# Cross-attention and quantised feed-forward on eight cores: half of the key weights loaded ahead of a token tile, key products placed between the token transposes, the first query product regrouped by terms

## The chip, the cores and the metric

The program runs on one Trainium2 chip, on all 8 of its NeuronCores, with no traffic between cores. Every core works on 512 tokens of its own and reads the same weights from HBM; the four cores of a batch also read the same context. A core has TensorE (PE; weight loads are counted apart as PEld), VectorE (DVE), ScalarE (ACT), GpSimd (POOL) and SyncE (SP), which issues the loads and stores. The metric is the device time in microseconds (us) of the slowest core.

## The reference

Two residual blocks follow each other on `x` (2 x 2048 x 512, fp32): cross-attention over 128 context rows with 16 heads of width 32, and a feed-forward product whose two operands are first rounded, per block of 32, to a six-bit grid.

```python
x = x + _L0_xattn_ref(_layernorm(x), ctx, ctx, mask, W_Q, W_K, W_V, W_O)
x = x + _L0_ffn_ref(_layernorm(x), weight, bias)

def _L0_xattn_ref(query, key, value, mask, W_Q, W_K, W_V, W_O):
    Q, K, V = split_heads(query @ W_Q), split_heads(key @ W_K), split_heads(value @ W_V)
    scores = jnp.einsum('bhqd,bhkd->bhqk', Q, K) / jnp.sqrt(jnp.float32(D_K))
    attn = jax.nn.softmax(jnp.where(m, -jnp.inf, scores), axis=-1)
    return merged(jnp.einsum('bhqk,bhkd->bhqd', attn, V)) @ W_O

def _L0_ffn_ref(x, weight, bias):          # xd, wd: both rounded to the grid, per block of 32
    return xd @ wd.T + bias
```

## The kernel before

A core's 512 tokens are four token tiles of 128 x 512. All engines' programs are written out by hand, one straight list per engine; semaphores tie them together, no scheduler reorders anything. What an engine does next is what stands next in its list, and if that waits, all behind it waits too.

The part around the change is the first fifth of the program.

- SP issues the loads, in one queue, in this order: token tile 0, the context, token tiles 1 and 2, the first half of the key weights (`wk_raw`, 512 KB), token tile 3, the second half, and then the query weights `wq_raw` (256 + 256 + 512 KB) and the other weights. In the trace the four token tiles are all named `x` (`x<-in_x`).
- DVE makes each tile's layer norm: statistics (line 623, `stats<-x`), variance (lines 614 and 619), then, after POOL has raised the variance to -1/2 (`rstd`), the normalised tile `xn` (line 630). Its list goes: statistics of tiles 0 and 1, `xn` of tile 0, **statistics of tile 2, `xn` of tile 1**, variance of tile 2, low part of transposed tile 0, `xn` of tile 2, statistics of tile 3, low part of tile 1, `xn` of tile 3, low parts of tiles 2 and 3.
- PE transposes each normalised tile (`xT(i)`, line 870, `scores<-ident,xn`: four instructions), ACT rounds the transposed tile to a high part `xnT_hi`, DVE subtracts for the low part `xnT_lo`. The query weights are cut the same way into `wq_hi` (ACT) and `wq_lo` (DVE, then POOL), so that a product of fp32 numbers is three products: high by high, low by high, high by low.
- The key product is four column chunks of 128 (line 923, `bank<-ctxT,wk_raw`). Each is four matmuls, in the trace eight instructions since a plain fp32 matmul is recorded as two. Chunks 0 and 1 need the first half of `wk_raw`, chunks 2 and 3 the second.
- `keep_warm(n)` (line 884) issues n matmuls on a tile of ones whose result nobody reads.
- `queries(c, k)` (line 939) makes the three products of column chunk `c`, contraction chunk `k`; twelve matmuls of 128x512 make one query chunk. Chunk 0 stands behind the key product and waits for all four low parts and for the low part of the query weights.

PE's first query matmul is called the query start below. Behind it come the other query chunks, head maxima, scores, softmax, the output projection and the feed-forward, none of which the change touches.

Of the kernel before, what the change touches and what calls it, by code (L numbers as in the profile page):

```python
# [31 lines left out]
def attention_ffn(nc, x, ctx, mask, w_q, w_k, w_v, w_o, w_f, bias, out):  # L32
# [7 lines left out]
    TILES = TOK // P  # L40
    KC = D // P
# [17 lines left out]
    def col(c):  # L59
        return slice(c * P, (c + 1) * P)  # L60

    with ExitStack() as es:
        def sb(name, shape, dt=F32):
            return es.enter_context(nc.sbuf_tensor(name, shape, dt))
# [9 lines left out]
        wq = [sb(f"wq_{s}", [P, KC, D], F32R) for s in ("hi", "lo")]  # L74
# [35 lines left out]
        xnT = [sb(f"xnT_{s}", [P, KC, TOK], F32R) for s in ("hi", "lo")]  # L110
# [32 lines left out]
        bank_q = bank[2:4]  # L143
# [7 lines left out]
        bank_warm = bank[7]  # L151
# [80 lines left out]
        wq_hi = sem("wq_hi")  # L232
        wq_lo = [sem(f"wq_lo{i}") for i in range(2)]
# [8 lines left out]
        xnT_hi = sem("xnT_hi")  # L242
        xnT_lo = sem("xnT_lo")
        q_full = sem("q_full")
        q_hi = sem("q_hi")
        q_lo = sem("q_lo")
# [45 lines left out]
        @block.sync  # L292
        def _(sp):
            def load_tokens(i):
                sp.dma_start(x1[:, i, :], x_tile[i]).then_inc(x_in[i], 16)

            def load_keys(h):
                sp.dma_start(wk_raw[:, :, half(h)], by_k(w_k)[:, :, half(h)]).then_inc(wk_in[h], 16)

            load_tokens(0)  # L300
            sp.dma_start(ctx_sb[:], ctx).then_inc(ctx_in, 16)
            load_tokens(1)
            load_tokens(2)
            load_keys(0)
            load_tokens(3)
            load_keys(1)
            for p in range(2):
                sp.dma_start(wq_raw[:, two(p), half(0)], by_k(w_q)[:, two(p), half(0)]).then_inc(wq_in[p], 16)
            sp.dma_start(wq_raw[:, :, half(1)], by_k(w_q)[:, :, half(1)]).then_inc(wq_in[2], 16)
            sp.dma_start(wf_raw[:], by_k(w_f)).then_inc(wf_in, 16)  # L310
            sp.dma_start(wv_raw[:], by_k(w_v)).then_inc(wv_in, 16)
            sp.dma_start(wo_raw[:], by_k(w_o)).then_inc(wo_in, 16)
            sp.dma_start(bias_rows[:], bias.rearrange("(o n) -> o n", o=1).to_broadcast([P, D])).then_inc(bias_in, 16)

            for n, (i, columns, _) in enumerate(out_parts):
                sp.wait_ge(o_ready, n + 1)
                sp.dma_start(out_tile[i][:, columns], x1[:, i, columns]).then_inc(stored, 16)
            sp.wait_ge(stored, 16 * len(out_parts))
# [548 lines left out]
        def _(pe):  # L867
# [13 lines left out]
            def keep_warm(n, spare):  # L881

                for _ in range(n):
                    nc.tensor.matmul(spare[:, 0:P], warm_tile[:], warm_tile[:], start=True, stop=True)  # L884

            def xT(i):

                pe.wait_ge(xn_ready, i + 1)
                if i == 3:
                    pe.wait_ge(mask_step, 3)  # L890
                transpose_chunks(bank_xT[i], xn[:, i, :]).then_inc(xT_full, 1)
# [6 lines left out]
                             stop=True).then_inc(mask_col_full, 1)  # L898
            nc.tensor.matmul(bank_mask[:, 0:P], ones_raw[0:1, :], m_row[:], start=True,
                             stop=True).then_inc(spread_mask_full, 1)  # L900
# [5 lines left out]
                             stop=True).then_inc(before_full, 1)  # L906
# [3 lines left out]
            for k in range(KC):  # L910
                last = nc.tensor.matmul(bank_ctx[:, col(k)], ctx_sb[:, col(k)], pick[:], start=True, stop=True)
            last.then_inc(ctxT_full, 1)
            keep_warm(1, bank_warm)
            xT(0)
            keep_warm(2, bank_warm)
            xT(1)
            pe.wait_ge(ctxT_ready, 1)
            for c in range(KC):
                if c in (1, 2):
                    xT(c + 1)  # L920
                pe.wait_ge(wk_in[c // 2], 16)
                for k in range(KC):
                    last = nc.tensor.matmul(bank_k[:, col(c)], wk_raw[:, k, col(c)], ctxT[:, k, :], start=k == 0,  # L923
                                            stop=k == KC - 1)
            last.then_inc(k_full, 1)

            def queries(c, k):

                if c == 0 and k in (0, 2):
                    pe.wait_ge(wq_lo[0], k // 2 + 1)  # L930
                if k == 0:
                    if c >= 2:
                        pe.wait_ge(wq_lo[1], c - 1)
                    if c == 0:
                        pe.wait_ge(xnT_lo, TILES)
                    if c >= 2:
                        pe.wait_ge(q_lo, c - 1)
                for n, (a, b) in enumerate(((0, 0), (0, 1), (1, 0))):
                    last = nc.tensor.matmul(bank_q[c % 2], wq[a][:, k, col(c)], xnT[b][:, k, :],  # L939
                                            start=k == 0 and n == 0, stop=k == KC - 1 and n == 2)  # L940
                if k == KC - 1:
                    last.then_inc(q_full, 1)
# [147 lines left out]
                    done.then_inc(ff_full, 1)  # L1090


            for k in range(KC):
                queries(0, k)
            for c in range(1, KC):
                queries(c, 0)
                queries(c, 1)
# [87 lines left out]
```

## Time and profile before

| | us |
|---|---|
| median of 3 timed runs (lowest to highest) | 86.35 (86.25 to 86.86) |
| the profiled execution's own time | 86.16 |
| its span on the slowest core, core 7 | 84.5 |
| spans of the 8 cores | 83.6 to 84.5 |
| PE busy on that core | 77.6 (92%) |
| DVE, POOL, ACT busy | 62.0, 45.7, 37.6 |

The span runs from the first to the last instruction of a core, and the time is 1.7 us more than the longest span. PE is busy in nearly all of it, but that is a share over stages with different limits: in the first 17 us PE mostly passes the time that tokens take to come in and be normalised, partly with matmuls on the tile of ones. All times in rows are microseconds from the span's start of the core named.

### The profile page before, as it was taken

The page shows a single profiled execution, that of the slowest core. Times are in us where ns is not written, and L with a number is a line of the kernel's source. Part 1 is how long each engine was busy: PE and PEld are TensorE (multiplying, and loading weights), DVE is VectorE, ACT ScalarE, POOL GpSimd, SP SyncE. Part 2 cuts the span into 40 slices and gives each one's busy share as a digit, 9 for nine tenths or more (in the row PEclk, how much of TensorE's full clock was granted, in tenths as well). Part 3 has the DMA queues.
Part 4 walks back from the last instruction along what each step waited for, and adds up shares of the span by engine and source line. Part 5 has one row for each costly group of instructions (what it writes and reads, how often), then busy time and mean ns, then how long its engine had stood idle before and what let it go on. Part 6 is the DMA issues. An engine that isn't in the chain of part 4 may idle for free.

```text
span 84.5 us, 1458 instructions; the slowest of 8 cores (83.6 to 84.5 us)
## 1 busy us (share of the span) xinstructions
PE 77.6 (92%) x532; PEld 57.6 (68%) x532; DVE 62.0 (73%) x138; ACT 37.6 (45%) x58; POOL 45.7 (54%) x65
## 2 busy tenths in 40 slices
PE   4998899899998998999999997999999989999970
PEld 4796899888885883546373744456888866787760
DVE  1365998696989995996756989953799999706840
ACT  3302222962034049755998785242255366051100
POOL 6502322079982609998054057341017978999920
PEclk9999999999999999999999999999999999999999
DMA  1969999998993000000000000000000000001252
GB/s 31 270 120 288 274 318 364 373 312 249 336 242 51 12 0 0 0 0 0 8 0 0 0 0 8 0 0 0 0 0 4 4 8 0 0 0 78 104 221 94
DMA packets 5305, 7.96 MB, mean 94 GB/s; under 512 B 306, under 2 KB 2610, under 8 KB 5298
## 3 DMA queue, kind: packets, MB, share of 16 engines
q1 hardware_dynamic: 5296, 7.87, 31.9%
q8 instruction: 4, 0.07, 0.3%
q14 instruction: 3, 0.02, 0.1%
q10 hardware_dynamic: 2, 0.00, 0.0%
HBM read 6.82 MB, written 1.05 MB: 93 GB/s over the span
## 4 chain that ended last, share of the span: by engine, by line
PE 51%; DVE 13%; ACT 9%; POOL 9%; DMA 7%; issue 5%; POOLq 2%; SPq 1%; DVEq 0%
PE scores L877 10%; PE scores L939 9%; DMA x<-in_x 7%; PE scores L988 4%; PE bank L870 4%; PE scores L870 3%; PE bank L973 3%; POOL xnT_lo L429 3%; PE bank L923 3%; PE scores L1087 3%; PE bank L1087 3%; ACT wv_raw L536 3%; PE bank L1019 2%; POOL x L458 2%; PE bank L957 2%
## 5 line engine op out<-in xcount | busy, mean ns | idle before, releaser
L704 DVE TENSOR_REDUCE row_max<-bank 128x4 f32<-128x512 f32 x16 | 9.9, 667 | 0.0
L347 POOL TENSOR_TENSOR rstd<-veps,mhalf 128x1 f32<-128x1 f32 x8 | 4.4, 550 | 7.7 <-DVE veps L619 7.7
L957 PE MATMUL bank<-k_diag,q 128*128 128x512 f32 x16 | 7.4, 484 | 0.3 <-DVE row_max L704 0.3
L396 POOL TENSOR_TENSOR wf_raw<-grid,scl 128x512 f32<-128x512 fp8e4 x4 | 4.1, 1047 | 6.4 <-ACT grid L504 6.4
L385 POOL TENSOR_TENSOR ratio<-wq_raw,rscl 128x512 f32<-128x512 f32 x4 | 4.2, 1049 | 5.7 <-DVE rscl L721 5.7
L429 POOL TENSOR_TENSOR xnT_lo<-xn,xnT_hi 128x512 fp32r<-128x512 f32 x3 | 3.8, 1283 | 6.1 <-DVE xnT_hi L768 3.2
L877 PE MATMUL scores<-wo_hi,xnT_hi 128*128 128x512 f32 x16 | 6.7, 419 | 0.2 <-issue 0.2
L939 PE MATMUL scores<-xnT_hi,wq_hi 128*128 128x512 f32 x16 | 6.4, 402 | 0.2 <-DVE wq_lo L610 0.2
L359 POOL TENSOR_TENSOR k_diag<-k,head_rows 128x512 fp32r<-128x512 f32 x4 | 4.2, 1051 | 4.1 <-ACT k L484 4.1
L884 PE MATMUL bank<-warm_tile 128*128 128x128 f32 x18 | 5.3, 447 | 1.1 <-DVE warm_tile L633 1.1
L939 PE MATMUL scores<-xnT_lo,wq_hi 128*128 128x512 f32 x16 | 6.3, 396 | 0.0
L877 PE MATMUL scores<-wo_lo,xnT_hi 128*128 128x512 f32 x16 | 6.3, 395 | 0.0
L939 PE MATMUL scores<-xnT_hi,wq_lo 128*128 128x512 f32 x16 | 6.3, 394 | 0.0
L877 PE MATMUL scores<-wo_hi,xnT_lo 128*128 128x512 f32 x16 | 6.3, 393 | 0.0
L1087 PE MATMUL bank<-wf_hi,k_diag 128*128 128x512 f32 x16 | 5.5, 412 | 0.4 <-ACT k_diag L484 0.2
L1087 PE MATMUL scores<-wf_hi,k_diag 128*128 128x256 f32 (+1 forms) x24 | 5.8, 328 | 0.1
L504 ACT ACTIVATE grid<-ratio 128x512 fp8e4<-128x512 f32 x8 | 5.0, 624 | 1.4 <-POOL ratio L385 1.4
L747 DVE RECIPROCAL ctx_sb<-bank 128x128 f32<-128x128 f32 x4 | 3.8, 958 | 2.0 <-PE bank L1019 2.0
L484 ACT ACTIVATE k_diag<-bank 128x512 fp32r<-128x512 f32 x4 | 2.4, 598 | 6.5 <-PE bank L870 6.5
L884 PEld LDWEIGHTS bank<-warm_tile 128*128 128x128 f32 x18 | 4.4, 328 | 1.3 <-DVE warm_tile L633 1.1
L385 POOL TENSOR_TENSOR ratio<-wf_raw,rscl 128x512 f32<-128x512 f32 x4 | 4.2, 1051 | 1.8 <-DVE rscl L721 1.8
L458 POOL TENSOR_TENSOR x<-x,bias_rows 128x512 f32<-128x512 f32 x4 | 5.1, 1296 | 0.0
(125 smaller groups left out, 203.4 us busy)
## 6 DMA issues: line engine op xcount, KB each, us to landing
x<-in_x SPq DMA_DIRECT2D x4, 256.0 KB, 5.7
wk_raw<-in_L_xattn_W_K SPq DMA_DIRECT2D x2, 512.0 KB, 8.7
wf_raw<-in_L_ffn_weight SPq DMA_DIRECT2D x1, 1024.0 KB, 11.7
wv_raw<-in_L_xattn_W_V SPq DMA_DIRECT2D x1, 1024.0 KB, 12.1
wo_raw<-in_L_xattn_W_O SPq DMA_DIRECT2D x1, 1024.0 KB, 14.2
out_x<-x SPq DMA_DIRECT2D x3, 256.0 KB, 2.1
wq_raw<-in_L_xattn_W_Q SPq DMA_DIRECT2D x2, 256.0 KB, 9.4
wq_raw<-in_L_xattn_W_Q SPq DMA_DIRECT2D x1, 512.0 KB, 9.7
```

The source lines that it names most:

```text
L347: nc.gpsimd.tensor_tensor(rstd[at], veps[at], mhalf[:], ALU.pow).then_inc(rstd_ready, 1)
L385: nc.gpsimd.tensor_tensor(blocks(ratio[:, m % 2, :]), blocks(src), per_block(rscl[:, m, :]), ALU.mult).then_inc(ratio_ready, 1)
L429: nc.gpsimd.tensor_tensor(attnT[1][:, c, :], attn[:, c, :], attnT[0][:, c, :].bitcast(F32), ALU.subtract).then_inc(attnT_lo[0], 1)
L458: nc.gpsimd.tensor_tensor(x1[:, i, :], x1[:, i, :], bias_rows[:], ALU.add).then_inc(bias_added, 1)
L504: nc.scalar.activation(grid[:, m % 2, :], ratio[:, m % 2, :], ACT.Copy, bias=-TIE, saturate=False).then_inc(grid_ready, 1)
L704: nc.vector.tensor_reduce(row_max[:, i, c // 2, c % 2:P:DH], bank_mx[n % 3].rearrange("p (h k) -> p h k", k=P), AX_X, ALU.max).then_inc(mx ...
L870: last = nc.tensor.transpose(dst[:, col(k)], src[:, col(k)], ident[:])
L877: done = nc.tensor.matmul(dst, lhs(a, k), rhs(c, k), start=first and n == 0, stop=last and n == len(terms) - 1)
L884: nc.tensor.matmul(spare[:, 0:P], warm_tile[:], warm_tile[:], start=True, stop=True)
L939: last = nc.tensor.matmul(bank_q[c % 2], wq[a][:, k, col(c)], xnT[b][:, k, :], start=k == 0 and n == 0, stop=k == KC - 1 and n == 2)
L957: nc.tensor.matmul(bank_mx[n % 3], q2[:, 0, c, col(i)], k_diag[:, c, :, :].rearrange("p h k -> p (h k)"), start=True, stop=True).then_inc( ...
L1087: done = nc.tensor.matmul(ff[:, columns], xdT[part][i % 2][:, k, :], wf[c][:, k, columns], start=part == 0 and k == 0 and c == 0, stop=par ...
```

## The change

Three edits, all in the stage before the query start and in the first query chunk.

- SP issues the first half of the key weights ahead of token tile 2.
- PE's list: the two idle matmuls between the transposes of tiles 0 and 1 are gone. Key chunk 0 now stands between the transposes of tiles 0 and 1, chunk 1 between those of tiles 1 and 2, chunk 2 between those of tiles 2 and 3, and chunk 3 after that of tile 3. Only chunk 3 is left behind the last transpose, where chunks 2 and 3 were.
- The first query chunk is made in three rounds of four matmuls: high by high over all of the contraction, then high tokens by low weights, then low tokens by high weights. The first round waits for all four high token parts, for three of the four low parts and for the first high part of the query weights; the low parts of the weights and the fourth low token part are waited for only ahead of the rounds that read them.

```diff
             load_tokens(0)
             sp.dma_start(ctx_sb[:], ctx).then_inc(ctx_in, 16)
             load_tokens(1)
+            load_keys(0)
             load_tokens(2)
-            load_keys(0)
             load_tokens(3)
             load_keys(1)
...
             keep_warm(1, bank_warm)
             xT(0)
-            keep_warm(2, bank_warm)
-            xT(1)
             pe.wait_ge(ctxT_ready, 1)
             for c in range(KC):
                 if c in (1, 2):
-                    xT(c + 1)
+                    xT(c)
+                if c == 3:
+                    xT(3)
                 pe.wait_ge(wk_in[c // 2], 16)
...
+            def first_queries():
+
+                for part, (a, b) in enumerate(((0, 0), (1, 0), (0, 1))):
+                    for k in range(KC):
+                        if part == 0:
+                            if k == 0:
+                                pe.wait_ge(xnT_hi, TILES)
+                                pe.wait_ge(xnT_lo, TILES - 1)
+                            if k in (0, 2):
+                                pe.wait_ge(wq_hi, k // 2 + 1)
+                        if part == 1 and k in (0, 2):
+                            pe.wait_ge(wq_lo[0], k // 2 + 1)
+                        if part == 2 and k == 0:
+                            pe.wait_ge(xnT_lo, TILES)
+                        last = nc.tensor.matmul(bank_q[0], wq[a][:, k, col(0)], xnT[b][:, k, :],
+                                                start=part == 0 and k == 0, stop=part == 2 and k == KC - 1)
+                last.then_inc(q_full, 1)
...
-            for k in range(KC):
-                queries(0, k)
+            first_queries()
             for c in range(1, KC):
                 queries(c, 0)
```

SP's queue, first loads of the program; `wk_raw` is a half of the key weights, `x` a token tile, 128x512 a whole one. A line with - is the kernel before's, one with + the changed kernel's.

```order
 L295 DMA x<-in_x 128x512
 L301 DMA ctx_sb<-in_ctx 128x512
+L295 DMA x<-in_x 128x512
+L298 DMA wk_raw<-in_L_xattn_W_K 128x4x256
 L295 DMA x<-in_x 128x512 x2
-L298 DMA wk_raw<-in_L_xattn_W_K 128x4x256
-L295 DMA x<-in_x 128x512
 L298 DMA wk_raw<-in_L_xattn_W_K 128x4x256
```

The half of the key weights has moved ahead of one token tile; all other loads keep their places.

PE from the idle matmul ahead of the first transpose to the query start, in the kernel before (`scores<-ident,xn` is a token transpose, `bank<-ctxT,wk_raw` a key chunk):

```order
L884 MATMUL bank<-warm_tile 128x128
L870 MATMUL scores<-ident,xn 128x128 x4
L884 MATMUL bank<-warm_tile 128x128 x2
L870 MATMUL scores<-ident,xn 128x128 x4
L923 MATMUL bank<-ctxT,wk_raw 128x128 x4
L870 MATMUL scores<-ident,xn 128x128 x4
L923 MATMUL bank<-ctxT,wk_raw 128x128 x4
L870 MATMUL scores<-ident,xn 128x128 x4
L923 MATMUL bank<-ctxT,wk_raw 128x128 x8
L939 MATMUL scores<-xnT_hi,wq_hi 128x512
L939 MATMUL scores<-xnT_lo,wq_hi 128x512
L939 MATMUL scores<-xnT_hi,wq_lo 128x512
```

The same stretch of PE in the changed kernel:

```order
L884 MATMUL bank<-warm_tile 128x128
L870 MATMUL scores<-ident,xn 128x128 x4
L923 MATMUL bank<-ctxT,wk_raw 128x128 x4
L870 MATMUL scores<-ident,xn 128x128 x4
L923 MATMUL bank<-ctxT,wk_raw 128x128 x4
L870 MATMUL scores<-ident,xn 128x128 x4
L923 MATMUL bank<-ctxT,wk_raw 128x128 x4
L870 MATMUL scores<-ident,xn 128x128 x4
L923 MATMUL bank<-ctxT,wk_raw 128x128 x4
L941 MATMUL scores<-xnT_hi,wq_hi 128x512 x4
L941 MATMUL scores<-xnT_hi,wq_lo 128x512 x4
L941 MATMUL scores<-xnT_lo,wq_hi 128x512 x4
```

Each key chunk has moved one transpose up, the two idle matmuls are gone, and the query terms stand by kind instead of by contraction chunk. DVE's, ACT's and POOL's lists are the same in both kernels.

## Rows read from the trace of the kernel before

**Rows 1.** Head of the profile page.

```profile
span 84.5 us, 1458 instructions; the slowest of 8 cores (83.6 to 84.5 us)
```

**Rows 2.** Spans of the cores, two of the eight.

```profile
core 0: 83.6 us, clock 1.000
...
core 7: 84.5 us, clock 0.999
```

**Rows 3.** Timeline of PE on core 0 at the query start (start, duration, instruction).

```profile
15.96 0.50 PE L939 MATMUL scores<-xnT_hi,wq_hi 128*128 128x512 f32 x1 [0.23 <-DVE wq_lo L610]
```

**Rows 4.** Timeline of PE on core 7, from the first transpose to the query start.

```profile
8.66 1.11 PE L870 MATMUL scores<-ident,xn 128*128 128x128 f32 x4 [0.60 <-DVE xn L630]
9.57 1.06 PE L884 MATMUL bank<-warm_tile 128*128 128x128 f32 x4
10.42 1.06 PE L870 MATMUL scores<-ident,xn 128*128 128x128 f32 x4
11.28 1.72 PE L923 MATMUL bank<-ctxT,wk_raw 128*128 128x128 f32 x8
12.84 0.60 PE L870 MATMUL scores<-ident,xn 128*128 128x128 f32 x4
...
14.17 0.60 PE L870 MATMUL scores<-ident,xn 128*128 128x128 f32 x4
14.61 1.95 PE L923 MATMUL bank<-ctxT,wk_raw 128*128 128x128 f32 x16
16.78 0.51 PE L939 MATMUL scores<-xnT_hi,wq_hi 128*128 128x512 f32 x1 [0.23 <-DVE wq_lo L610]
```

**Rows 5.** Timeline of DVE on core 7, 7 to 21 us.

```profile
7.46 0.69 DVE L623 BATCH_NORM_STATS2 stats<-x 128x6 f32<-128x512 f32 x1 [1.01 <-DMA x<-in_x]
8.07 0.53 DVE L630 TENSOR_SCALAR xn<-x,mv,rstd 128x512 f32<-128x512 f32 x1
...
8.80 0.68 DVE L623 BATCH_NORM_STATS2 stats<-x 128x6 f32<-128x512 f32 x1
9.55 0.55 DVE L630 TENSOR_SCALAR xn<-x,mv,rstd 128x512 f32<-128x512 f32 x1
...
13.27 0.55 DVE L630 TENSOR_SCALAR xn<-x,mv,rstd 128x512 f32<-128x512 f32 x1
...
15.43 0.69 DVE L610 TENSOR_TENSOR xnT_lo<-scores,xnT_hi 128x512 fp32r<-128x512 f32 x1 [0.64 <-ACT xnT_hi L484]
16.04 1.28 DVE L610 TENSOR_TENSOR wq_lo<-wq_raw,wq_hi 128x512 fp32r<-128x512 f32 x2
...
20.52 0.69 DVE L610 TENSOR_TENSOR q<-scores,q 128x512 fp32r<-128x512 f32 x1 [0.75 <-ACT q L484]
```

**Rows 6.** Timeline of ACT on core 7, 14 to 17 us.

```profile
14.80 0.60 ACT L484 ACTIVATE xnT_hi<-scores 128x512 fp32r<-128x512 f32 x1 [0.73 <-PE scores L870]
15.30 1.14 ACT L484 ACTIVATE wq_hi<-wq_raw 128x512 fp32r<-128x512 f32 x2
```

**Rows 7.** Chain that ended last, core 7: the first two query chunks.

```profile
16.78 4.48 PE scores L939 x18
```

**Rows 8.** Token tile 2, core 7: its load's issue (2.2 us), and us to landing.

```profile
L295 SPq DMA_DIRECT2D x<-in_x x1: 429/429/429, 2.2 to 2.2; - x1
DMA to landing us min/median/max: 5.7/5.7/5.7
```

**Rows 9.** Timeline of SP on core 7: first half of the key weights.

```profile
2.64 0.43 SPq L298 DMA_DIRECT2D wk_raw<-in_L_xattn_W_K  x1
```

**Rows 10.** That half's us to landing, core 7.

```profile
DMA to landing us min/median/max: 8.2/8.2/8.2
```

**Rows 11.** The same on core 4, issued at 2.6 us.

```profile
DMA to landing us min/median/max: 7.8/7.8/7.8
```

**Rows 12.** Windows of core 7; last columns: granted PE clock, DMA share, GB/s.

```profile
7.90:10.84 2.94, 2.33 (x11) 2.18 (x11) 2.73 (x9) 0.96 (x2) 0.94 (x2) 1.00 0.90 270
...
13.00:15.00 2.00, 2.00 (x21) 2.00 (x19) 1.45 (x3) 0.79 (x2) 0.24 (x1) 1.00 1.07 389
```

More of the change, by code:

```diff
@@ L925, in _ @@
             last.then_inc(k_full, 1)
-            def queries(c, k):
[L929 to L937, printed above, removed]
+            def first_queries():
[14 more added lines that the diff above has]
+                last.then_inc(q_full, 1)
+            def queries(c, k):
+                if k == 0 and c >= 2:
+                    pe.wait_ge(wq_lo[1], c - 1)
+                    pe.wait_ge(q_lo, c - 1)
                 for n, (a, b) in enumerate(((0, 0), (0, 1), (1, 0))):
```

## The prediction

> **What bounds the kernel now.** I read the head of the page and the spans of the cores first, then PE's timeline up to the query start, then the engines that PE waits for there, and last the loads. The span is 84.5 us on core 7 and 83.6 us on core 0 [rows 1, 2]. Core 0 begins its first query matmul at 15.96 us [rows 3], core 7 at 16.78 us [rows 4]. From there to the end core 0 takes 83.6 - 15.96 = 67.6 us and core 7 takes 84.5 - 16.78 = 67.7 us. So the rest of the program runs the same whatever came before, and what the query start loses or gains is lost or gained in the end, microsecond for microsecond. The time is made by the core whose query start is last; everything below is worked out on core 7.
>
> Up to the query start three chains meet on that core.
>
> - DVE: the statistics of tile 2 begin at 8.80 us, `xn` of tile 1 at 9.55, `xn` of tile 3 at 13.27 and lasts 0.55 [rows 5]. That one ends at 13.82, and PE begins the last transpose at 14.17 [rows 4]: PE came late there, by 0.35 us, because it was still at the key product.
> - PE worked at its lower clock level early on: eight pieces of a key chunk take 1.72 us at 11.28 and sixteen take 1.95 us at 14.61 [rows 4]. The granted clock that the windows print is 1.00 in both stretches [rows 12], so the level, 1.2 or 2.4 GHz, is read from the durations: the first is the lower, the second the upper.
> - Behind the last transpose: two key chunks to 16.56 us, ACT's high part of tile 3 from 14.80 and the high parts of the query weights from 15.30 [rows 6], DVE's low part of tile 3 from 15.43 and of the query weights from 16.04 [rows 5]. PE's wait of 0.23 us ends on that last one [rows 4]. From the start of the last transpose to the query start it is 16.78 - 14.17 = 2.61 us.
>
> **The change part by part.**
>
> The rounds and the key chunk moved up (a gain). With one key chunk behind the last transpose PE is through 0.44 + 0.98 = 1.4 us after that transpose began (four starts of 0.11 us, 14.17 to 14.61, and half of the 1.95 us of sixteen pieces [rows 4]). What is late next is the high parts: ACT starts tile 3's 14.80 - 14.17 = 0.63 us after the transpose, goes on to the query weights 15.30 - 14.80 = 0.50 us later, and the first of their two pieces takes 1.14 / 2, about 0.6 [rows 6], so that with a few hundredths for the semaphore the first round starts 1.8 us after the transpose. The later rounds are covered: eighteen query matmuls take 4.48 us [rows 7], 0.25 each, so round two begins at 1.8 + 1.0 = 2.8. DVE has the first low part of the weights at 16.04 + 0.64 - 14.17 = 2.5 and the second at 16.04 + 1.28 - 14.17 = 3.15 [rows 5]; they are wanted at 2.8 and 3.3. Round three wants what came before these. The cover is thin, 0.15 us at the second; what it falls short would be waited for one to one. The twelve matmuls cost 3.0 us in either order. So this part takes 2.61 - 1.8 = 0.8 us out. At its other end the first query chunk then is ready 0.8 us earlier against DVE, which now sits idle 0.75 us ahead of its subtraction [rows 5]: that idle time is used up, no more.
>
> The two idle matmuls removed: nothing by themselves. In their place stands key chunk 0, twice as long, and PE waits for the tokens anyway.
>
> The load moved (a loss). Token tile 2 is issued at 2.2 us and lands 5.7 us later, at 7.9 [rows 8]. The half of the key weights is issued at 2.64 [rows 9] and lands 8.2 us later, at 10.84 [rows 10]. In the changed queue the same bytes stand ahead of the tile's end as stood ahead of the half's end, so I put the tile at 10.84 us and the keys ahead of it. The bounds: the 512 KB took 2.94 us behind the tile, a stretch that moved 270 GB/s [rows 12], and at the fastest rate that the rows show, 389 GB/s [rows 12], they would take 1.35 us and the tile would land at 7.9 + 1.35 = 9.25. I take the first, as it is read off at the very place in the queue; 389 is read from later in it. The Trainium skill ("DMA: Bandwidth & Descriptors", section "Queues, rings and completion order") says that on each DMA engine a queue's descriptors are taken in ring order, which speaks against this move: tokens then wait for weights that nobody needs yet. The same page (section "Specifications") gives 435 GB/s as the ceiling of the fabric; by an estimate from that, 512 KB are 1.2 us, the tile lands at 9.1 and the query start comes at 15.8 us, the other sign. No stretch quoted here reaches that rate.
>
> What waits for it: DVE holds the statistics of tile 2 in its list ahead of `xn` of tile 1, so this `xn`, though its tile landed at 7.4 us [rows 5], is held as well, and behind it everything up to `xn` of tile 3. On PE the transpose of tile 1, the key chunks and all later transposes stand behind that. From the landing: `xn` of tile 1 begins 8.07 - 7.46 = 0.61 us after the statistics do, as it did for tile 0; from there to `xn` of tile 3 it is 13.27 - 9.55 = 3.72; that one lasts 0.55 [rows 5]; PE starts 8.66 - 8.60 = 0.06 after an `xn` has ended [rows 4, 5]. Sum 0.61 + 3.72 + 0.55 + 0.06 = 4.94 us from landing to last transpose, and with 1.8 to the query start 6.74. On PE key chunks and transposes fit in between at the upper level, as each transpose with its chunk is 1.4 us. The other loads keep their places in the queue.
>
> The sum: 10.84 + 6.74 = 17.58 us against 16.78, so **0.8 us later**. Of the 2.0 us by which the statistics of tile 2 slip (8.80 to 10.84) 0.35 was PE's own lateness, 0.14 the wait ahead of `xn` of tile 1 (0.75 us from the statistics to it now, 0.61 then), 0.8 comes back behind the last transpose, and the rest is the loss. Made against the profiled execution, 86.16 + 0.8 = 86.96 us; the median of the runs shown, 86.35, is 0.2 above that execution, so the forecast is **87.2 us**. On core 4 the half landed at 2.6 + 7.8 = 10.4 us [rows 11], by which its query start is 17.1: the second latest is only half a microsecond better, and the slowest of 8 draws decides.
>
> **The rivals.**
>
> - The keys run fast (not slower). If the half takes 1.35 us instead of 2.94, the tile lands at 9.25 on core 7, the query start is 9.25 + 6.74 = 16.0, and 0.8 us are gained: 85.4 by the profiled time, 85.6 by the median. It decides at a landing of 16.78 - 6.74 = 10.04 us: any earlier and the change doesn't lose. For it: 389 GB/s at 13 us, and the page's ceiling named above. Against it: 270 GB/s in the stretch itself, and that the other cores gain less: core 0, which starts its queries at 15.96 us now [rows 3], needs its tile by 15.96 - 6.74 = 9.2 us merely to stay where it is, so that another core becomes the last. This case is 85.6 to 86.2.
> - The low clock lasts (slower by more). On core 7 PE sat idle for 0.60 us ahead of the first transpose [rows 4] and then worked without a gap, and the upper level came only in the key chunk that began at 11.28. With the change there are idle stretches where there was none: at the lower level chunk 0 ends near 9.7 + 1.7 = 11.4, and the transpose of tile 1 can't start before 10.84 + 0.61 + 0.55 + 0.06 = 12.06. If on some core the upper level then doesn't come until about 16 us, PE is the bound: transposes at 0.85 (10.42 to 11.28) and chunks at 1.7 [rows 4] from 12.06 on put two transposes and a chunk to 15.5, chunk 2 to 16.7, and the query start at 16.7 + 1.8 = 18.5. That is 1.7 us later than now, 88.1 by the median, and up to 89 if the first query chunk is at the lower level too.
> - The move does nothing: the tile lands near 8 us all the same, as if the DMA engines took it past the keys. Then only the gain of 0.8 and most of PE's 0.35 remain: 85.2. Against it: the tile's landing now is half a microsecond behind that of tile 1 [rows 5, 8], like a queue in order.
>
> **How the numbers follow.** The tile behind the keys, 87.2 us with its own range 86.7 to 87.7: 0.53. Low clock on the slowest core, 87.8 to 89: 0.23. Fast keys, 85.6 to 86.2: 0.17. No effect of the move: 0.07. 1% is 0.86 us, about what a measurement of this kernel can tell from no change; slower means over 87.2, faster under 85.5. The likeliest case lies with its middle on that bound and gives half to each side, 0.27 and 0.26. Slower: 0.27 + 0.23 = 0.50. Faster: the last case, 0.07. Same: 0.43. The range 86.0 to 88.6 leaves out the last case, the better half of the fast keys and the tail of the low clock.
>
> **What the changed profile would show.** Statistics of tile 2 on DVE waiting for a load and beginning between 10 and 11 us on the slowest core: the loss. A last transpose 4.9 us behind that. A query start 1.8 us behind the last transpose, with the wait ahead of it on ACT's high parts: the gain. From there 67.7 us to the end as before. Key chunks of 1.7 us later than 14 us would be the low clock. The prediction is wrong if the tile lands before 10 us on every core, or if DVE's low parts keep the rounds waiting.

## The result and the profile after

| | before | changed |
|---|---|---|
| median of 22 runs each (us) | 86.40 | 87.19 |
| lowest to highest | 85.82 to 88.35 | 86.63 to 90.20 |
| ratio, 95% interval | | 1.0073 [1.0045, 1.0100] |

The changed kernel is 0.8 us slower, 0.7% by the ratio and 0.9% by the medians. The profiled execution of the changed kernel is one of its long ones (89.17 us), which count in the medians here and below but not in the ratios. In it two cores, 3 and 5, are late, for reasons told below; the rows are therefore first those of core 7, which is not.

The head of its page and the spans of three cores:

```profile
span 87.5 us, 1450 instructions; the slowest of 8 cores (84.1 to 87.5 us)
...
core 3: 87.5 us, clock 1.000
...
core 5: 86.4 us, clock 0.980
...
core 7: 84.9 us, clock 1.000
```

The load of token tile 2 on core 7 (issue at 2.6 us, then us to landing), which answers to [rows 8]:

```profile
L295 SPq DMA_DIRECT2D x<-in_x x1: 502/502/502, 2.6 to 2.6; - x1
...
DMA to landing us min/median/max: 7.4/7.4/7.4
```

It landed at 10.0 us; before, tile 2 was there at 7.9 on the core shown. DVE's timeline on core 7, which answers to [rows 5]:

```profile
10.03 0.69 DVE L623 BATCH_NORM_STATS2 stats<-x 128x6 f32<-128x512 f32 x1 [1.40 <-DMA x<-in_x]
10.64 0.53 DVE L630 TENSOR_SCALAR xn<-x,mv,rstd 128x512 f32<-128x512 f32 x1
...
14.33 0.55 DVE L630 TENSOR_SCALAR xn<-x,mv,rstd 128x512 f32<-128x512 f32 x1
...
16.86 1.28 DVE L610 TENSOR_TENSOR wq_lo<-wq_raw,wq_hi 128x512 fp32r<-128x512 f32 x2
```

DVE now sits idle 1.40 us for the tile, tile 1 is normalised only behind that, and tile 3 at 14.33. PE on the same core, which answers to [rows 4]:

```profile
8.46 1.06 PE L870 MATMUL scores<-ident,xn 128*128 128x128 f32 x4
9.48 1.61 PE L923 MATMUL bank<-ctxT,wk_raw 128*128 128x128 f32 x8
11.23 0.66 PE L870 MATMUL scores<-ident,xn 128*128 128x128 f32 x4
...
14.93 0.66 PE L870 MATMUL scores<-ident,xn 128*128 128x128 f32 x4 [0.67 <-DVE xn L630]
15.42 1.06 PE L923 MATMUL bank<-ctxT,wk_raw 128*128 128x128 f32 x8
16.88 1.18 PE L941 MATMUL scores<-xnT_hi,wq_hi 128*128 128x512 f32 x4 [0.40 <-ACT wq_hi L484]
```

The last transpose waits for DVE, then one key chunk follows, and the query start waits 0.40 us for ACT's high part of the query weights, no longer for DVE's low one. From the tile's landing (the start of its statistics) to the query start it is 16.88 - 10.03 = 6.85 us, from the last transpose 16.88 - 14.93 = 1.95, and to the end 84.9 - 16.88 = 68.0. On seven of the eight cores the first of these distances is 6.85 to 6.92 us; only core 3 has more.

On core 5 the tile came late, and the keys ahead of it too. Its DVE, its PE, and windows of it whose third column from the end is the granted clock:

```profile
11.81 0.69 DVE L623 BATCH_NORM_STATS2 stats<-x 128x6 f32<-128x512 f32 x1 [3.19 <-DMA x<-in_x]
```

```profile
8.40 0.66 PE L870 MATMUL scores<-ident,xn 128*128 128x128 f32 x4
11.27 2.05 PE L923 MATMUL bank<-ctxT,wk_raw 128*128 128x128 f32 x8 [2.21 <-DMA wk_raw<-in_L_xattn_W_K]
13.11 1.06 PE L870 MATMUL scores<-ident,xn 128*128 128x128 f32 x4
...
16.72 0.66 PE L870 MATMUL scores<-ident,xn 128*128 128x128 f32 x4
17.21 1.06 PE L923 MATMUL bank<-ctxT,wk_raw 128*128 128x128 f32 x8
18.67 0.71 PE L941 MATMUL scores<-xnT_hi,wq_hi 128*128 128x512 f32 x2 [0.40 <-ACT wq_hi L484]
```

```profile
8.00:11.00 3.00, 0.94 (x7) 0.52 (x5) 0.59 (x3) 1.19 (x2) 0.55 (x1) 1.00 0.85 267
11.30:14.50 3.20, 3.20 (x15) 3.20 (x16) 2.59 (x7) 0.29 (x1) 0.55 (x1) 0.50 0.80 278
15.00:18.00 3.00, 2.93 (x27) 2.74 (x26) 2.12 (x6) 1.19 (x3) 0.55 (x1) 1.00 1.07 388
```

PE had already worked at the upper level, 2.4 GHz; it then sat idle 2.21 us for the first half of the keys, and key chunk 0 and what followed ran at 0.50, 1.2 GHz: 2.05 us for a chunk instead of 1.06. That cost this core nothing. By the last transpose the level was up again, DVE's normalised tile 3 ended at 16.66 us, PE began 0.06 us behind it, and the query start lies 18.67 - 11.81 = 6.86 us behind the tile, as on core 7. Core 5 is late by its tile alone.

Core 3, the slowest, has a late tile and a late clock. Its DVE and PE:

```profile
11.97 0.69 DVE L623 BATCH_NORM_STATS2 stats<-x 128x6 f32<-128x512 f32 x1 [3.74 <-DMA x<-in_x]
...
16.27 0.55 DVE L630 TENSOR_SCALAR xn<-x,mv,rstd 128x512 f32<-128x512 f32 x1
```

```profile
11.42 2.05 PE L923 MATMUL bank<-ctxT,wk_raw 128*128 128x128 f32 x8 [1.84 <-DMA wk_raw<-in_L_xattn_W_K]
...
14.11 1.92 PE L923 MATMUL bank<-ctxT,wk_raw 128*128 128x128 f32 x8
...
17.85 0.60 PE L870 MATMUL scores<-ident,xn 128*128 128x128 f32 x4
...
19.74 0.48 PE L941 MATMUL scores<-xnT_hi,wq_hi 128*128 128x512 f32 x1 [0.40 <-ACT wq_hi L484]
```

Here the printed clock is 1.00 throughout, but the durations, 2.05 and 1.92 us for a key chunk, are those of the lower level, which this core left only at about 17 us. PE was the bound: the normalised tile 3 ended at 16.82, and the last transpose began at 17.85. The query start is 19.74 - 11.97 = 7.77 us behind the tile. So of the 2.86 us by which core 3 starts its queries behind core 7, 1.94 are the later tile and 0.92 the clock.

### The profile page after: what moved, and what is told of

Read it like the earlier page. It is cut to its first block, busy times and chain, and to the rows that moved or that the text cites. A ratio compares the mean times of both kernels' runs of the same rounds, so it can differ in the third digit from the quotient of the medians.

```text
span 87.5 us, 1450 instructions; the slowest of 8 cores (84.1 to 87.5 us)
## 1 busy us (share of the span) xinstructions
PE 79.1 (90%) x528; PEld 58.2 (67%) x528; DVE 62.3 (71%) x138; ACT 37.5 (43%) x58; POOL 45.8 (52%) x65
## 4 chain that ended last, share of the span: by engine, by line
PE 51%; DMA 10%; ACT 10%; DVE 8%; POOL 7%; issue 7%; POOLq 1%; SPq 1%; DVEq 0%
DMA wk_raw<-in_L_xattn_W_K 10%; PE scores L877 10%; PE scores L951 6%; PE bank L923 6%; PE scores L1000 4%; PE scores L941 3%; PE bank L870 3%; PE bank L985 3%; PE bank L969 3%; POOL xnT_lo L429 3%; PE scores L1099 2%; PE scores L870 2%; PE bank L1099 2%; ACT wv_raw L536 2%; PE bank L1031 2%
## 5 line engine op out<-in xcount | busy, mean ns | idle before, releaser
L923 PE MATMUL bank<-ctxT,wk_raw 128*128 128x128 f32 x32 | 6.4, 364 | 1.8 <-DMA wk_raw<-in_L_xattn_W_K 1.8
L923 PEld LDWEIGHTS bank<-ctxT,wk_raw 128*128 128x128 f32 x32 | 5.9, 277 | 2.2 <-issue 2.2
L484 ACT ACTIVATE xnT_hi<-scores 128x512 fp32r<-128x512 f32 x4 | 2.4, 597 | 7.8 <-PE scores L870 7.8
L623 DVE BATCH_NORM_STATS2 stats<-x 128x6 f32<-128x512 f32 x4 | 2.8, 690 | 4.1 <-DMA x<-in_x 4.1
L884 PE MATMUL bank<-warm_tile 128*128 128x128 f32 x14 | 4.3, 454 | 1.1 <-DVE warm_tile L633 1.1
L969 PEld LDWEIGHTS bank<-k_diag,q 128*128 128x128 f32 x16 | 3.0, 188 | 3.0 <-DVE row_max L704 1.3
```

The costliest lines, as they stand in the source:

```text
L484: nc.scalar.activation(dst, src, ACT.Copy, scale=scale).then_inc(ready, 1)
L969: nc.tensor.matmul(bank_mx[n % 3], q2[:, 0, c, col(i)], k_diag[:, c, :, :].rearrange("p h k -> p (h k)"), start=True, stop=True).then_inc( ...
```

## The experiments

Theory A is the prediction's: the moved load makes tile 2 late and DVE's list hands that on (a loss), and fewer key chunks behind the last transpose with the rounds are a gain. Theory B says that the load is harmless and PE's list without its idle matmuls loses. C and D came up on the way: C says that the loss is PE's lower clock level alone, D that an idle stretch of PE ahead of the second transpose brings the lower level and so makes the load's loss larger. The runs came in four groups on four chips. The granted clock was 0.81 in parts of the stretch from about 18 to 37 us on some cores in each group (on core 0 of e10 it is 68.6 us from the query start to the end, where it is 67.6 to 68.1 without), and on three of the chips the kernel before took 86.8 to 87.2 us instead of 86.3. Across groups I compare ratios, each to the kernel before on the same chip.

**e1_load_alone.** Only the load is moved.

```diff
             load_tokens(1)
+            load_keys(0)
             load_tokens(2)
-            load_keys(0)
             load_tokens(3)
```

> Only the load moves; PE's list and the first query chunk are those of the kernel before. Theory A (the moved load is the loss, the regrouped list a gain of 0.8 us): the last transpose comes as late as in the changed kernel, 4.9 us behind tile 2, and the query start stays 2.6 us behind it as before, so the time is about 0.7 us over the changed kernel and 1.5 over the one before: 87.9 us (87.5 to 88.5). Theory B (the load is harmless, the loss comes from PE's new list without its idle matmuls): 86.4 us, as before (86.1 to 86.7).

Measured: 89.32 us median against 86.30, ratio 1.0315 [1.0248, 1.0382]. That the load is harmless, theory B's first half, falls. Theory A has the sign, but the loss is twice what it gave. Core 1, with DVE's row of tile 2 and PE's query start:

```profile
10.28 0.69 DVE L623 BATCH_NORM_STATS2 stats<-x 128x6 f32<-128x512 f32 x1 [1.66 <-DMA x<-in_x]
```

```profile
11.48 0.66 PE L870 MATMUL scores<-ident,xn 128*128 128x128 f32 x4 [1.11 <-DVE xn L630]
...
17.85 0.50 PE L939 MATMUL scores<-xnT_hi,wq_hi 128*128 128x512 f32 x1 [0.22 <-DVE wq_lo L610]
```

Here the sum of the prediction holds: 17.85 - 10.28 = 7.57 us against 4.94 + 2.61 = 7.55. But core 0, whose tile came earlier, at 9.85 us, started its queries later, at 18.02. Its transposes and key chunk, and the window around them:

```profile
11.05 1.10 PE L870 MATMUL scores<-ident,xn 128*128 128x128 f32 x4 [1.52 <-DVE xn L630]
11.95 1.91 PE L923 MATMUL bank<-ctxT,wk_raw 128*128 128x128 f32 x8
13.66 1.02 PE L870 MATMUL scores<-ident,xn 128*128 128x128 f32 x4
```

```profile
11.30:14.40 3.10, 3.10 (x16) 3.10 (x16) 2.90 (x7) 0.60 (x1) 1.10 (x2) 0.50 0.91 271
```

With the two idle matmuls done, PE sat idle 1.52 us ahead of the second transpose and fell to the lower level for the work that followed, where it had done a transpose in 0.66 us before: theory D. On the six cores of this profile whose level did not fall, the query start is 7.57 us behind tile 2; on cores 0 and 3, where it fell, 8.17 and 8.16. The lower level cost 0.6 us on these.

**e2_order_and_rounds.** The changed kernel with its loads as before.

```diff
-            load_keys(0)
             load_tokens(2)
+            load_keys(0)
             load_tokens(3)
```

> PE's new list and the three rounds, with the loads in the order of the kernel before. Theory A: tile 2 lands near 8 us again, the last transpose is where it was or up to 0.5 us later on a core whose first half of the keys lands last (chunk 0 then holds the transpose of tile 1), and the query start is 1.9 us behind it instead of 2.6: 85.8 us, 0.6 under the kernel before (85.4 to 86.3). Theory B: the new list is what loses, so about 0.8 us over the kernel before, 87.2 us.

Measured: 87.41 us against 86.30, ratio 1.0095 [1.0055, 1.0136]. Theory A's expectation falls here: the new list without the early load loses, by about what theory B gave. PE and DVE of core 7:

```profile
8.46 1.06 PE L870 MATMUL scores<-ident,xn 128*128 128x128 f32 x4
10.05 2.04 PE L923 MATMUL bank<-ctxT,wk_raw 128*128 128x128 f32 x8 [0.53 <-DMA wk_raw<-in_L_xattn_W_K]
11.89 1.06 PE L870 MATMUL scores<-ident,xn 128*128 128x128 f32 x4
```

```profile
13.62 0.69 DVE L610 TENSOR_TENSOR xnT_lo<-scores,xnT_hi 128x512 fp32r<-128x512 f32 x1 [1.28 <-ACT xnT_hi L484]
14.23 0.54 DVE L630 TENSOR_SCALAR xn<-x,mv,rstd 128x512 f32<-128x512 f32 x1
```

The normalised tile 1 was ready at 9.85 us, but its transpose stood behind key chunk 0, which waited for the keys and ran at the lower level. So DVE waited for tile 1's high part, and since that low part stands ahead of the normalised tile 3 in its list, tile 3 came at 14.23 instead of 13.0. On core 5 the keys landed at 11.6 and PE waited 2.57 us. How much the wait does and how much the level, cores 1 and 3 tell, which waited equally long:

```profile
10.28 1.13 PE L923 MATMUL bank<-ctxT,wk_raw 128*128 128x128 f32 x8 [1.23 <-DMA wk_raw<-in_L_xattn_W_K]
...
15.80 1.17 PE L941 MATMUL scores<-xnT_hi,wq_hi 128*128 128x512 f32 x4 [0.40 <-ACT wq_hi L484]
```

```profile
10.42 2.04 PE L923 MATMUL bank<-ctxT,wk_raw 128*128 128x128 f32 x8 [1.24 <-DMA wk_raw<-in_L_xattn_W_K]
...
17.46 0.71 PE L941 MATMUL scores<-xnT_hi,wq_hi 128*128 128x512 f32 x2 [0.40 <-ACT wq_hi L484]
```

Core 1, at the upper level, starts its queries earlier than any core of the kernel before (15.96 to 16.78); core 3, at the lower, 1.66 us later than core 1. So the held transpose loses where the key chunks run at the lower level. This list lacks the two idle matmuls, and no run puts them back under these loads: whether they would have kept the level up, as theory B has it, isn't shown. The late tile and the held transpose are two ends of one queue: whichever stands behind, tokens or keys, holds PE.

**e3_rounds_alone.** The rounds only, with loads and PE's list as before.

```diff
-            for k in range(KC):
-                queries(0, k)
+            first_queries()
```

> Only the first query chunk is regrouped; loads and PE's order up to it are those of the kernel before. Both theories: PE is then held by the two key chunks behind the last transpose, which end 2.4 us after it began, against a query start at 2.65 us now: 0.2 us gained, 86.2 us (86.0 to 86.4). More than 0.4 us would say that the chunk moved up has no part in the gain.

Measured: 86.10 us against 86.30, ratio 0.9950 [0.9918, 0.9982]: inside the range. On core 3 the last transpose began at 13.60 and the query start, which now waits for nothing but PE's own key chunks, at 15.79: 2.2 us behind it, where I had put 2.4. In the trace the rounds alone thus gain 0.45 us and not 0.2, and the chunk moved up is left with the step from 2.2 to 1.95.

**e4_after_warm.** The changed kernel with idle matmuls in both gaps.

```diff
             xT(0)
+            keep_warm(2, bank_warm)
             pe.wait_ge(ctxT_ready, 1)
             for c in range(KC):
+                if c == 1:
+                    keep_warm(2, bank_warm)
                 if c in (1, 2):
                     xT(c)
```

> The changed kernel with two idle matmuls put back behind the first transpose and two more behind key chunk 0, where PE waits for tokens. Theory A: the median hardly moves, 87.0 us (86.7 to 87.3), since PE waits there anyway; what it can take away is the tail of runs over 87.9 us, if that comes from cores whose PE stays at the lower clock level across the idle stretches. Theory B: the missing idle matmuls are the loss, so 86.4 us, as before.

Measured: 87.09 us, ratio 1.0046 [1.0007, 1.0086]; the interval overlaps that of the changed kernel. The median is theory A's, theory B's time, as before, is just outside the interval. Two of 12 runs are over 87.9 against 6 of 22: too few to tell whether the idle matmuls take anything off the long runs. The slowest core of the profile (core 6, 86.0 us) was late by its loads alone: its tile 2 came at 11.45 us.

**e5_xn_first.** The changed kernel, DVE normalises tile 1 first.

```diff
             x_variance(1)
-            x_stats(2)
             x_norm(1)
+            x_stats(2)
             x_variance(2)
```

> The changed kernel with one swap in DVE's list: the normalised tile 1 ahead of the statistics of tile 2. Theory A (tile 2 is late and DVE's list hands its lateness to tile 1 and on): tile 1 is normalised near 9 us and its transpose follows key chunk 0; from the landing of tile 2 one instruction of 0.4 to 0.6 us drops out of the chain, so the query start is 0.4 us earlier and the idle stretch of PE ahead of the second transpose is gone: 86.7 us (86.4 to 87.0), with fewer runs over 87.9. Theory C (the loss is PE's lower clock level alone, not the chain on DVE): the same gain only in the highest runs, the low ones stay at 86.6 to 86.8. Neither reason holding: 87.2 us.

Measured: ratio 1.0025 [0.9987, 1.0064], on a chip where the kernel before took 87.19 and this 87.26 us. On core 0 tile 1 is normalised at 9.29, tile 2 comes at 10.07 and the query start at 16.61: 6.54 us from the one to the other instead of 6.85, so 0.3 us of the 0.4 that I had put. The ratio moved the same way, but the intervals overlap, so the trace shows the gain and the timing doesn't prove it.

**e6_chunk2_and_rounds.** Loads as before, transpose of tile 1 ahead of chunk 0 as before, chunk 2 ahead of the last transpose, and the rounds.

```diff
-                if c in (1, 2):
-                    xT(c + 1)
+                if c == 1:
+                    xT(2)
+                if c == 3:
+                    xT(3)
...
-            for k in range(KC):
-                queries(0, k)
+            first_queries()
```

> Loads and idle matmuls of the kernel before, the transpose of tile 1 ahead of key chunk 0 as there, but key chunk 2 ahead of the last transpose, and the three rounds. If what makes the new list lose with the old loads is chunk 0 standing ahead of the transpose of tile 1, this one wins: the query start 1.95 us behind the last transpose instead of 2.2 with the rounds alone, 85.9 us (85.6 to 86.3). If key chunks between the transposes lose as such, because chunk 2 then waits for the second half of the keys (12.3 to 13.4 us) and holds the last transpose: 86.5 us or more, and one or two runs over 87.5.

Measured: 86.73 us against 87.19, ratio 0.9948 [0.9905, 0.9990]. So a key chunk between transposes does no harm as such. What e2 has and this run hasn't is chunk 0 ahead of the transpose of tile 1 and the two missing idle matmuls; the two are not told apart. The step from the last transpose to the query start is 15.56 - 13.66 = 1.90 us on core 3, but chunk 2 held that transpose a little, and the sum is no better than the rounds alone.

**e7_both_halves.** The changed kernel with twice the bytes ahead of tile 2.

```diff
             load_keys(0)
+            load_keys(1)
             load_tokens(2)
             load_tokens(3)
-            load_keys(1)
```

> The changed kernel with both halves of the key weights ahead of tile 2, so twice the bytes. Theory A: tile 2 lands about as much later again as the first half made it, some 1.5 to 2.1 us, and the query start with it: 89.0 us (88.5 to 90.5). If the landing doesn't follow the bytes ahead of it: 87.2 us.

Measured: 89.72 us against 87.19, 2.9% by the medians (ratio 1.0170 [1.0090, 1.0249]). Core 1:

```profile
11.44 0.69 DVE L623 BATCH_NORM_STATS2 stats<-x 128x6 f32<-128x512 f32 x1 [3.14 <-DMA x<-in_x]
```

```profile
18.29 0.47 PE L941 MATMUL scores<-xnT_hi,wq_hi 128*128 128x512 f32 x1 [0.40 <-ACT wq_hi L484]
```

The tile lands 1.4 us later than on core 7 of the changed kernel, and the query start comes 6.85 us behind it, the same distance. On five of the eight cores the granted clock fell to 0.50 besides, in the gap that now lies between chunk 0 and the second transpose.

**e8_quarter.** Half the bytes ahead of tile 2: key chunk 0 alone, chunk 1 behind tile 2.

```diff
+                cut = half(1) if h == 2 else col(h)
-                sp.dma_start(wk_raw[:, :, half(h)], by_k(w_k)[:, :, half(h)]).then_inc(wk_in[h], 16)
+                sp.dma_start(wk_raw[:, :, cut], by_k(w_k)[:, :, cut]).then_inc(wk_in[h], 16)
...
             load_keys(0)
             load_tokens(2)
+            load_keys(1)
             load_tokens(3)
-            load_keys(1)
+            load_keys(2)
...
-                pe.wait_ge(wk_in[c // 2], 16)
+                pe.wait_ge(wk_in[min(c, 2)], 16)
```

> The changed kernel with only key chunk 0 (256 KB) loaded ahead of tile 2, chunk 1 between tiles 2 and 3, the second half as before. Theory A: tile 2 lands about 1 us earlier than with the half ahead of it, chunk 0 is there by 8.5 to 9 us, and the query start is up to 1 us earlier: 86.3 us (85.8 to 86.8). If the landing doesn't follow the bytes: 87.2 us.

Measured: 87.22 us against 87.19, ratio 0.9996 [0.9955, 1.0037]: 0.7% under the changed kernel's ratio, as expected in sum. Core 2 had its tile at 8.08 us and its query start at 14.95, 6.9 us later again. But it isn't core 2 that makes the time. PE of core 7:

```profile
11.92 0.60 PE L872 MATMUL scores<-ident,xn 128*128 128x128 f32 x4
14.69 1.16 PE L925 MATMUL bank<-ctxT,wk_raw 128*128 128x128 f32 x8 [2.17 <-DMA wk_raw<-in_L_xattn_W_K]
15.69 0.60 PE L872 MATMUL scores<-ident,xn 128*128 128x128 f32 x4
...
17.59 0.70 PE L943 MATMUL scores<-xnT_hi,wq_hi 128*128 128x512 f32 x2 [0.40 <-ACT wq_hi L486]
```

The second half of the keys, one transfer further back, landed at 14.65 there, and the last transpose stands behind chunk 2: a new wait takes what the earlier tile gave.

**e9_load_and_rounds.** e1 with the rounds of e3, PE's list up to the query start as before.

```diff
             load_tokens(1)
+            load_keys(0)
             load_tokens(2)
-            load_keys(0)
...
-            for k in range(KC):
-                queries(0, k)
+            first_queries()
```

> The moved load and the three rounds, with PE's list up to the query start as in the kernel before (two idle matmuls, then the transpose of tile 1, then the key chunks one transpose later). It stands between the load alone (3% over the kernel before) and the changed kernel (0.7%), and tells which of the other two edits pays the load back. Theory A (each edit has its own price behind the last transpose: 2.65 us with neither, 2.2 with the rounds, 1.95 with both): 0.4 to 0.5 us under the load alone, 2.5% over the kernel before. Theory D (key chunk 0 in the gap ahead of the second transpose is what pays, because PE otherwise idles there and falls back to its lower clock level with three key chunks still to do): the same 2.5%, and with chunk 0 moved as well the rest of the way. If the rounds alone bring it within 1% of the kernel before, the moved chunks are worth nothing.

Measured: five of its six runs lie at 88.39 to 90.86 us against 87.17 (in the sixth two cores took 394 us, as once in the kernel before on that chip); the ratio is 1.0209 [1.0128, 1.0290]. That overlaps e1's, so the timing doesn't show that the rounds pay anything next to the moved load alone; they don't bring it within 1%. The trace does: on the cores whose level did not fall (4, 5 and 7) the query start is 7.10 us behind tile 2, where it is 7.57 in e1. Core 1 fell to 0.50 from 11.3 to 14.4 us behind an idle stretch of 1.75 us.

**e10_load_warm.** e1 with five idle matmuls instead of two.

```diff
             xT(0)
-            keep_warm(2, bank_warm)
+            keep_warm(5, bank_warm)
             xT(1)
```

> The load alone, with five idle matmuls instead of two behind the first transpose, which do no work but fill PE's idle stretch there. Theory D (lower clock level in the key chunks because of that idle stretch): the time falls to the sum of rows without it, 1.7% to 2% over the kernel before instead of 3%. Theory A (the loss is the late tile, the clock has little part): 3% as with the load alone.

Measured: 88.34 us against 87.17, ratio 1.0120 [1.0083, 1.0158]. Three matmuls that compute nothing give back 1.9% of the 3.15% that the moved load costs alone (on another chip, each against the kernel before there; the intervals lie apart). Theory D holds. Core 0, the same window as in e1:

```profile
11.30:14.40 3.10, 3.04 (x24) 2.72 (x24) 2.92 (x8) 1.19 (x2) 1.08 (x2) 1.00 1.02 341
```

Its second transpose came as late as in e1 and still behind 1.67 us of waiting for DVE, yet the granted clock stayed at 1.00. On all eight cores the second transpose took 0.65 or 0.66 us, and the query start is 7.56 or 7.57 us behind tile 2.

**e11_tokens_first.** The opposite order of loads, with the rounds.

```diff
             load_tokens(2)
+            load_tokens(3)
             load_keys(0)
-            load_tokens(3)
             load_keys(1)
...
-            xnT_lo_part(0)
-            x_norm(2)
             x_stats(3)
+            x_norm(2)
             x_variance(3)
+            xnT_lo_part(0)
+            x_norm(3)
             xnT_lo_part(1)
-            x_norm(3)
             xnT_lo_part(2)
...
             xT(1)
+            keep_warm(2, bank_warm)
             pe.wait_ge(ctxT_ready, 1)
...
-            for k in range(KC):
-                queries(0, k)
+            first_queries()
```

> The opposite of the change, with its rounds kept: all four token tiles ahead of both halves of the keys, the statistics of tile 3 ahead of the normalised tile 2 in DVE's list, the low part of tile 0 behind the variance of tile 3 and that of tile 1 behind the normalised tile 3, PE's list as before with two idle matmuls more behind the second transpose. If the tokens' way through DVE and POOL sets the query start, tile 3 is normalised 0.5 to 0.8 us earlier, and the query start with it: 0.9% under the kernel before (0.5% to 1.3%). If instead the keys are what PE then waits for (landing 10.5 to 11.5 us): 0 to 0.5% under.

Measured: 87.29 us against 87.17, ratio 0.9995 [0.9949, 1.0041]: the second branch. On core 7 tile 3 is normalised at 12.14 us, but chunk 0 waits 0.56 us for the keys and PE reaches the last transpose at 13.73.

**e12_no_rounds.** The changed kernel without its rounds.

```diff
-            first_queries()
+            for k in range(KC):
+                queries(0, k)
             for c in range(1, KC):
```

> The changed kernel without its rounds: load and key chunks moved, the first query chunk in the order of the kernel before. Theory A: the query start waits for DVE's low parts again, 2.65 us behind the last transpose instead of 1.95, all else as in the changed kernel: 0.7 us over it, 1.5% over the kernel before (1.2% to 1.9%). Theory D (nearly all that pays the load back is key chunk 0 in PE's idle stretch, which keeps the clock up): little changes, 0.7% to 1.0% over the kernel before.

Measured: 88.16 us against 86.82, ratio 1.0177 [1.0124, 1.0230], 1.0% over the changed kernel's: theory A. Core 0:

```profile
14.65 0.66 PE L870 MATMUL scores<-ident,xn 128*128 128x128 f32 x4 [0.66 <-DVE xn L630]
15.14 1.06 PE L923 MATMUL bank<-ctxT,wk_raw 128*128 128x128 f32 x8
17.31 0.50 PE L939 MATMUL scores<-xnT_hi,wq_hi 128*128 128x512 f32 x1 [1.12 <-DVE wq_lo L610]
```

PE, through with its one key chunk, waits 1.12 us for DVE's low part, and starts 2.66 us behind the last transpose. The list without the rounds brings nothing there: the same 2.6 us as before the change, and on all eight cores 7.56 or 7.57 us behind tile 2, as with the load alone.

## Why the prediction was right or wrong

The forecast, 87.2 us, slower by 0.9%, was met by 87.19 us, and slower was the side given most. The way from the tile to the query start held. Other steps did not, and that the numbers meet so closely is in part luck.

- **The query start sets the end.** Right: 67.7 to 68.1 us from there to the end on all eight cores of the changed kernel, whose query starts lie 3.4 us apart.
- **Where tile 2 lands.** Right in kind: its landing follows the bytes ahead of it, by e7 and e8 too. The size was wrong for the core that the sum was made for. On core 7 the tile came at 10.0 us where I had 10.84, and the query start moved by 0.1 us (16.88 against 16.78), not by 0.8. What made the time is the latest of eight cores. On six cores of the profile the tile came between 9.5 and 10.3 us, on cores 3 and 5 at 11.97 and 11.81, a wider spread than the one execution of before had shown. The median time, less 1.7 us and less 67.8, is a latest query start of 17.7, and less 6.85 a landing of 10.8: an estimate, which takes the clock as undisturbed. That this is the figure read on core 7 is luck.
- **From the landing to the query start.** 6.74 predicted, 6.85 measured on core 7, and nearly the same on six others. The 0.1 lies behind the last transpose, 1.95 us instead of 1.8: ACT began 0.06 us later than I had it, and PE 0.14 us behind ACT's high part, where I put a few hundredths.
- **The gain behind the last transpose, 0.8 us.** Right in kind, a little too large: 2.65 - 1.95 = 0.7. The traces also say which part brings it. From tile 2 to the query start, on cores whose clock was undisturbed, it is 7.57 us with the load alone (e1), 7.56 with the key chunks moved as well (e12), 7.10 with the rounds (e9) and 6.85 with both. So the moved chunk is worth nothing without the rounds, which my one term for both did not say.
- **The loss by the load.** By the prediction's own terms the load alone would have cost 0.8 + 0.8, some 1.6 us; it cost 2.7 by the ratio and 3.0 by the medians. Of this the tile's lateness is 1.2%, about 1.0 us (e10), less than I put, and the rest the clock, which I had priced only as a rival for the changed kernel. The profile of e1, its fastest run, shows 0.6 us of that on two cores; the rest is argued from e10, not seen in a trace. In the changed kernel key chunk 0 fills the stretch in which PE would sit idle on most cores: with the chunks where they were it is 2.1% (e9), with them moved 0.7%. The prediction has a term neither for this cost nor for what pays it back, and the two nearly cancel: luck again.
- **The idle matmuls, worth nothing.** Within the changed kernel e4 couldn't tell it from nothing. Of the load alone it is wrong: three more of them were worth 1.9% there.
- **The rivals.** Fast keys: in part. On core 7 the half put the tile off by 2.1 us (7.9 to 10.0), between my 1.35 and 2.94. The estimate from the fabric ceiling on the page that I named there (the Trainium skill, "DMA: Bandwidth & Descriptors", section "Specifications") would have put the tile at 9.1 us. No core of the changed kernel's profile saw it so early, though with the same loads one core of e1 and one of e12 did (8.98 and 8.90 us); for the latest core the row of 270 GB/s was the better guide. No effect of the move: out. Low clock on some core: it does happen, and the sign that I gave for it, slow key chunks later than 14 us, is there on core 3, with PE as the bound. It cost 0.9 us, and the late tile put the query start past my 18.5, to 19.74. On core 5 the level fell too and cost nothing; that its query start of 18.67 is near my 18.5 is chance. The gap was another one than I named, ahead of chunk 0 and for the keys, not behind it for the tile.

What stays open: how often the long runs of the changed kernel are made by the clock and how often by late loads (core 3 is one execution, and e4 has too few), and whether e2 loses by its missing idle matmuls or by the order alone.

Two versions beat the kernel before, and so the changed one, by the same half per cent: the rounds alone (0.9950) and e6 (0.9948). The rounds alone are the smaller change.

## What to carry to other kernels

A load that is moved ahead of another in one queue is paid for by the one behind it; look up what stands behind that one in the list of the engine that waits for it, as here one tile held the next. When an engine's list is reordered, ask for each moved piece what it will wait for at its new place and who stands behind it. And price an idle stretch of TensorE not only by its length: what comes after it may run at half the clock, and useful work or a few matmuls on nothing in that stretch can be worth more than the wait itself. But follow the slow stretch to the engine that decides: on core 5 of the changed kernel it was over before it reached the chain that did. And where the slowest of eight cores makes the time, a landing read on one core is not the price.

## What the runs showed of the hardware

The granted clock fell to 0.50 behind idle stretches of 1.52 us on core 0 of e1, 1.75 us on core 1 of e9, 2.21 us on core 5 of the changed kernel and 2.57 us on core 5 of e2. Behind 1.67 us on core 0 of e10, with more matmuls ahead of it, and behind 1.95 and 2.00 us on cores 1 and 5 of e7 it did not: their second transposes took 0.66 and 0.65 us. So the length of the gap alone doesn't tell. The Trainium skill ("TensorE: Matmul & The Clock Gate", section "Why this matters for your kernels") warns of longer idle gaps between bursts of matmuls than any of these, behind which the engine is at its lower level again; here it fell behind shorter ones too, and the measurement decides. And in one execution, with the same program on each core, the statistics of tile 2 began as early as 9.46 us on core 2 and as late as 11.97 on core 3.
